# A decoder layer on one core: out-projection tiles started before the last scan unit, LayerNorm by batch, and K projected ahead of x's transposes

**Profiler page.** The page is one execution under the profiler, slowest core; times in us unless marked ns, Lnnn a source line. Parts: engine busy times, 40 slices in busy tenths (PEclk is TensorE's granted clock), DMA queues, the critical chain, the costliest instruction groups (busy, mean ns, idle before and its releaser), DMA issues.

```text
span 570.7 us, 7623 instructions
## 1 busy us (share of the span) xinstructions
PE 520.0 (91%) x2948; PEld 292.2 (51%) x2951; DVE 453.9 (80%) x597; ACT 356.4 (62%) x444; POOL 58.9 (10%) x63
## 2 busy tenths in 40 slices
PE   5798898999797999999999999999999999996554
PEld 3344676777684544544544445464554454454323
DVE  4597377976366789988988998946999999968986
ACT  1677666575015566666566567526877978738864
POOL 4000022533420000000000000000001010002212
PEclk9899889999799999999999999999999999998767
DMA  5305410002300000000000000204000000000001
GB/s 152 147 13 101 86 38 20 20 1 75 93 21 18 20 20 19 1 18 20 1 20 20 20 1 18 65 0 167 2 19 20 1 0 1 1 1 0 20 19 37
DMA packets 25508, 18.71 MB, mean 33 GB/s; under 512 B 3968, under 2 KB 24368, under 8 KB 25472
## 3 DMA queue, kind: packets, MB, share of 16 engines
q1 hardware_dynamic: 25472, 18.23, 11.6%
HBM read 16.58 MB, written 1.25 MB: 31 GB/s over the span
## 4 chain that ended last, share of the span: by engine, by line
PE 76%; DVE 12%; ACT 7%; issue 3%; DMA 1%; POOL 0%; POOLq 0%; ACTq 0%; DVEq 0%
PE ps L1503 20%; PE ps L1491 16%; PE ps L1453 12%; PE ps L1338 7%; PE ps L1536 4%; PE ps L1427 3%; PE ps L1512 2%; PE ps L1294 2%; PE ps L1382 1%; DVE fs L1145 1%; PE ps L1391 1%; DVE xc L789 1%; PE ps L1352 1%; DMA x_in<-in_x_dram 1%; PE ps L1399 1%
## 5 line engine op out<-in xcount | busy, mean ns | idle before, releaser
L581 ACT ACTIVATE e_buf<-ps,m_bias 128x1024 f32<-128x1024 f32 x128 | 135.9, 1112 | 68.6 <-PE ps L1491 68.4
L1503 PE MATMUL ps<-e_buf,v_all 128*64 128x512 f32 x512 | 123.7, 604 | 0.0
L953 DVE TENSOR_SCALAR e_buf<-e_buf 128x2048 f32<-128x2048 f32 x64 | 78.2, 1222 | 30.8 <-ACT e_buf L581 30.7
L964 DVE TENSOR_TENSOR e_sum<-e_sum,e_buf 128x2048 f32<-128x2048 f32 x31 | 70.8, 2282 | 0.0
L1503 PEld LDWEIGHTS ps<-e_buf,v_all 128*64 128x64 f32 x512 | 31.3, 136 | 60.3 <-issue 60.0
L1491 PE MATMUL ps<-q_hi,k_hi 64*128 64x512 f32 x256 | 57.6, 446 | 2.6 <-DVE xt_lo L904 1.9
L1491 PE MATMUL ps<-q_hi,k_lo 64*128 64x512 f32 x256 | 50.5, 390 | 0.0
L1491 PE MATMUL ps<-q_lo,k_hi 64*128 64x512 f32 x256 | 50.4, 389 | 0.0
L1491 PEld LDWEIGHTS ps<-q_hi,k_hi 64*128 64x128 f32 x256 | 24.0, 183 | 51.4 <-issue 44.8
L1294 PE MATMUL ps<-x_t,w_t 128*128 128x512 f32 x72 | 35.2, 634 | 4.4 <-ACT w_t L463 4.4
L517 ACT ACTIVATE v_all<-ps 128x512 f32<-128x512 f32 x32 | 19.0, 598 | 30.2 <-PE ps L1338 30.2
(11 more groups left out here) (220 smaller groups left out, 947.7 us busy)
## 6 DMA issues: line engine op xcount, KB each, us to landing
ctx_raw<-in_ctx_dram SPq DMA_DIRECT2D x8, 256.0 KB, 3.2
w_raw<-in_L_xattn_Wq_dram SPq DMA_DIRECT2D x16, 128.0 KB, 2.3
w_raw<-in_L_xattn_Wkv_dram SPq DMA_DIRECT2D x16, 128.0 KB, 2.3
wf_raw<-in_L_ffn_w_dram SPq DMA_DIRECT2D x2, 1024.0 KB, 7.3
x_in<-in_x_dram SPq DMA_DIRECT2D x1, 1024.0 KB, 5.9
w_rows<-in_L_attn_W_in_dram SPq DMA_DIRECT2D x2, 512.0 KB, 4.4
wv_raw<-in_L_xattn_Wkv_dram SPq DMA_DIRECT2D x1, 1024.0 KB, 12.3
cd_late<-ac_dram SPq DMA_DIRECT2D x4, 256.0 KB, 8.4
```

What stands on the lines that cost most here:

```text
L581: act.activation(e_buf[:, u % SLOTS, t], ps[:, 2 * t:2 * t + 2], ACT.Exp, bias=m_bias[:, col:col + 1], scale=AD ** -0.5).then_inc(e_done, 1)
L953: dve.tensor_scalar(e, e, E_LO, E_HI, ALU.max, ALU.min).then_inc(clip_done, 1)
L964: dve.tensor_tensor(e_sum[:], e_sum[:], e_buf[:, u % SLOTS], ALU.add).then_inc(sum_done, 1)
L1503: mm = pe.matmul(ps[AD * h:AD * (h + 1), 4 + g % 2], v_all[:, JT * b + jt, p * P + AD * h:p * P + AD * (h + 1)], e_buf[:, u % SLOTS, t, h] ...
```

**Old kernel.**

| | before |
|---|---|
| median of 3 runs | 571.58 us (570.97 to 575.47) |
| the profiled execution's own time | 572.39 us |
| span of the profile | 570.7 us |
| mean granted TensorE clock | 0.96 |
| PE busy | 520.0 us (91%) |
| PEld busy | 292.2 us (51%) |
| DVE busy | 453.9 us (80%) |
| ACT busy | 356.4 us (62%) |
| POOL busy | 58.9 us (10%) |

**Computes.**

```python
# x (2, 512, 256), ctx (2, 1024, 256); 16 heads of 32 in the scan, 16 heads of 64 in the attention
def mamba(u):                                  # state space layer, inner width 512
    z, xBC, dt = split(u @ W_in.T)
    x, Bm, Cm = split(silu(conv(xBC)))         # 4 taps along the sequence
    y = ssd_scan(x, softplus(dt + dt_bias), -exp(A_log), Bm, Cm, D)
    yg = y * silu(z)
    yn = yg * rsqrt(mean(yg * yg, -1) + 1e-5) * norm_w
    return yn @ W_out.T                        # out-projection, 512 -> 256
x = layernorm(x + mamba(x))
q, k, v = x @ Wq, *split(ctx @ Wkv)            # 16 heads
sim = clip(where(mask, q @ k.T * 0.125, -max), -5, 5)
x = layernorm(x + softmax(sim) @ v @ Wo + bo)
x = layernorm(x + bitlinear(gelu(bitlinear(x, w1, b1)), w2, b2))   # quantized feed-forward
```

**Patch.** TensorE projects token tiles 0 and 1 ahead of the last unit's `chunk_out`, and the others behind it, each waiting for its own unit to be gated. The sums of squares, their means and their roots are made for each batch by itself; batch 1's sums stand between tiles 6 and 7. On GpSimd the root of batch 0 stands ahead of the last unit's squares, and the lower half of the first pair's weights moves from GpSimd to VectorE (`weights_lower(0)`). VectorE does batch 0's residual, moments and variances ahead of batch 1's mean squares. The first pair's K is projected ahead of batch 0's transposes, on ScalarE and VectorE too its halves come ahead of those of x, and the wait for all lower halves of x moves behind `scores(0)`. The PSUM banks of x's transposes become 1, 2, 4 and 5. Two semaphores (`ln2_r`, `f_r`) are merged into `tok_r`, with their waits renumbered; that part isn't shown.

```diff
@@ -258,7 +258,7 @@
         PROJ_STEPS, PROJ_BANKS = (0, 1, None, 2), (7, 7, 6)
 
         BT = TT // B
-        X1_BANKS = (1, 2, 3, 4)
+        X1_BANKS = (1, 2, 4, 5)
         TILE_BANKS = (0, 2, 5)
         EARLY = PAIRS - 2
 
@@ -396,17 +396,16 @@
                 pool.wait_ge(sq_step, 3 * n + 2)
                 pool.tensor_tensor(sq_t[:, 0], sq_t[:, 0], sq_t[:, 1], ALU.add).then_inc(sq_step, 1)
 
-            for n in range(UNITS):
+            def scan_root(b):
+                cols = slice(BT * b, BT * (b + 1))
+                pool.wait_ge(ss_done, b + 1)
+                pool.tensor_tensor(r_tok[:, cols], ss[:, cols], half[:, cols], ALU.pow).then_inc(r_done, 1)
+
+            for n in range(UNITS - 1):
                 squares(n)
-
-
-            pool.wait_ge(ss_done, 1)
-            pool.tensor_tensor(r_tok, ss, half[:], ALU.pow).then_inc(r_done, 1)
-            def split(g):
-                pool.wait_ge(w_hi_done, g + 1)
-                pool.tensor_tensor(w_lo[:, g], w_raw[:], w_hi[:, g].bitcast(F32), ALU.subtract).then_inc(w_done, 1)
-
-            split(0)
+            scan_root(0)
+            squares(UNITS - 1)
+            scan_root(1)
             for b in range(B):
                 cols = slice(BT * b, BT * (b + 1))
                 pool.wait_ge(ln_var, b + 1)
@@ -562,10 +561,10 @@
                 act.activation(xt_hi[:, :, 2 * P * g:2 * P * (g + 1)], ps[:, X1_BANKS[g]].rearrange("p (k r) -> p k r", k=DK), ACT.Copy).then_inc(xt1_hi, 1)
 
             split(0)
+            for n in range(1, 3):
+                upper(0, 0, n, 7 - n, n - 1)
             for g in range(BT // 2):
                 x1_upper(g)
-            for n in range(1, 3):
-                upper(0, 0, n, 7 - n, n - 1)
             upper(0, 0, 0, 7, 2)
             for g in range(BT // 2, TT // 2):
                 x1_upper(g)
@@ -905,32 +904,55 @@
                                   ALU.subtract).then_inc(xt1_lo, 1)
 
 
-            dve.wait_ge(ss_pe, 1)
-            dve.tensor_scalar(ss, ps[:, 0, 0:TT], 1.0 / DI, EPS, ALU.mult, ALU.add).then_inc(ss_done, 1)
+            def mean_squares(b):
+                cols = slice(BT * b, BT * (b + 1))
+                dve.wait_ge(ss_pe, b + 1)
+                dve.tensor_scalar(ss[:, cols], ps[:, 0, cols], 1.0 / DI, EPS, ALU.mult, ALU.add).then_inc(ss_done, 1)
+
+            def scan_sums(tiles):
+                for i in tiles:
+                    dve.wait_ge(op_pe, i // 2 + 1)
+                    dve.wait_ge(r_done, i // BT + 1)
+                    dve.scalar_tensor_tensor(out=x1[:, i], in0=ps[:, 1 + i // 2, (i % 2) * D:(i % 2 + 1) * D],
+                                             scalar=r_tok[:, i:i + 1], in1=x1[:, i], op0=ALU.mult, op1=ALU.add).then_inc(ln_sum, 1)
+
+            def scan_moments(tiles):
+                for i in tiles:
+                    dve.wait_ge(ln_sum, i + 1)
+                    dve.bn_stats(bn6[:, i], x1[:, i]).then_inc(ln_step, 1)
+
+            def scan_variances(b):
+                tiles, cols = range(BT * b, BT * (b + 1)), slice(BT * b, BT * (b + 1))
+                for i in tiles:
+                    dve.wait_ge(ln_step, BT * b + i + 1)
+                    dve.bn_aggr(mv[:, i], bn6[:, i]).then_inc(ln_step, 1)
+                dve.wait_ge(ln_step, 2 * BT * (b + 1))
+                dve.tensor_scalar(ln_v[:, cols], mv[:, cols, 1], EPS, None, ALU.add).then_inc(ln_var, 1)
+
+            def scan_norms(b):
+                dve.wait_ge(ln_r, b + 1)
+                for i in range(BT * b, BT * (b + 1)):
+                    dve.tensor_scalar(x1[:, i], x1[:, i], mv[:, i, 0:1], ln_rstd[:, i:i + 1], ALU.subtract, ALU.mult).then_inc(x1_done, 1)
+
+            def weights_lower(g):
+                dve.wait_ge(w_hi_done, g + 1)
+                dve.tensor_tensor(w_lo[:, g % 2], w_raw[:], w_hi[:, g % 2].bitcast(F32), ALU.subtract).then_inc(w_done, 1)
+
+            mean_squares(0)
+            dve.wait_ge(ld_x, 32)
+            scan_sums(range(BT))
+            scan_moments(range(BT))
+            scan_variances(0)
+            weights_lower(0)
+            mean_squares(1)
             dve.wait_ge(ld_mask, 16)
             dve.tensor_copy(m_f[:], m_raw[:].bitcast(U8)).then_inc(m_step, 1)
-            dve.wait_ge(r_done, 1)
-            dve.wait_ge(ld_x, 32)
-            for b in range(B):
-                tiles, cols, step = range(BT * b, BT * (b + 1)), slice(BT * b, BT * (b + 1)), 2 * BT * b
-                for i in tiles:
-                    dve.wait_ge(op_pe, i // 2 + 1)
-                    dve.scalar_tensor_tensor(out=x1[:, i], in0=ps[:, 1 + i // 2, (i % 2) * D:(i % 2 + 1) * D],
-                                             scalar=r_tok[:, i:i + 1], in1=x1[:, i], op0=ALU.mult, op1=ALU.add).then_inc(ln_step, 1)
-                for i in tiles:
-                    dve.wait_ge(ln_step, step + i + 1)
-                    dve.bn_stats(bn6[:, i], x1[:, i]).then_inc(ln_step, 1)
-                for i in tiles:
-                    dve.wait_ge(ln_step, step + BT + i + 1)
-                    dve.bn_aggr(mv[:, i], bn6[:, i]).then_inc(ln_step, 1)
-                dve.wait_ge(ln_step, 3 * BT * (b + 1))
-                dve.tensor_scalar(ln_v[:, cols], mv[:, cols, 1], EPS, None, ALU.add).then_inc(ln_var, 1)
-                if b == 1:
-                    for g in range(BT // 2):
-                        x1_rests(g)
-                dve.wait_ge(ln_r, b + 1)
-                for i in tiles:
-                    dve.tensor_scalar(x1[:, i], x1[:, i], mv[:, i, 0:1], ln_rstd[:, i:i + 1], ALU.subtract, ALU.mult).then_inc(x1_done, 1)
+            scan_norms(0)
+            scan_sums(range(BT, BT + 2))
+            scan_moments(range(BT, BT + 2))
+            scan_sums(range(BT + 2, TT))
+            scan_moments(range(BT + 2, TT))
+            scan_variances(1)
 
             def lower(g, i, n, bank=7, at=None):
                 dve.wait_ge(qk_hi, 3 * g + (n if at is None else at) + 1)
@@ -941,6 +963,9 @@
 
             for n in range(1, 3):
                 lower(0, 0, n, 7 - n, n - 1)
+            for g in range(BT // 2):
+                x1_rests(g)
+            scan_norms(1)
             lower(0, 0, 0, 7, 2)
 
             dve.wait_ge(m_pe, 1)
@@ -968,10 +993,6 @@
                 if g:
                     dve.wait_ge(den_done, g)
                 dve.tensor_tensor(e_tot[:], e_sum[:, 0], e_sum[:, 1], ALU.add).then_inc(sum_done, 1)
-
-            def weights_lower(g):
-                dve.wait_ge(w_hi_done, g + 1)
-                dve.tensor_tensor(w_lo[:, g % 2], w_raw[:], w_hi[:, g % 2].bitcast(F32), ALU.subtract).then_inc(w_done, 1)
 
             def norm(g):
                 dve.wait_ge(r0_done, g + 1)
@@ -1414,20 +1435,39 @@
                     chunk_out(n - 1)
                 values(4 * n + 2)
                 values(4 * n + 3)
-            chunk_out(UNITS - 1)
-
-            pe.wait_ge(y_gated, UNITS)
-            for i in range(TT):
-                if i == 1:
-                    pe.wait_ge(sq_step, 3 * UNITS)
-                    for n in range(TT):
-                        mm = pe.matmul(ps[:, 0, n:n + 1], zs[:, 0, n * P:(n + 1) * P], ones[:, 0:1], start=True, stop=True)
-                    mm.then_inc(ss_pe, 1)
+
+            def out_tile(i):
+                b, c = divmod(i, NCH)
+                pe.wait_ge(y_gated, B * c + b + 1)
                 for t in range(CT):
                     mm = pe.matmul(ps[:, 1 + i // 2, (i % 2) * D:(i % 2 + 1) * D], xc[:, t, i * P:(i + 1) * P], wo_t[:, t],
                                    start=t == 0, stop=t == CT - 1)
                 if i % 2:
                     mm.then_inc(op_pe, 1)
+
+            def square_sums(b):
+                pe.wait_ge(sq_step, 3 * (UNITS - 1 + b))
+                if b:
+                    pe.wait_ge(ss_done, 1)
+                for i in range(BT * b, BT * (b + 1)):
+                    mm = pe.matmul(ps[:, 0, i:i + 1], zs[:, 0, i * P:(i + 1) * P], ones[:, 0:1], start=True, stop=True)
+                mm.then_inc(ss_pe, 1)
+
+            pe.wait_ge(seg_read, 2 * UNITS)
+            out_tile(0)
+            out_tile(1)
+            chunk_out(UNITS - 1)
+            square_sums(0)
+            pe.wait_ge(xdt_done, UNITS)
+            out_tile(2)
+            out_tile(3)
+            pe.wait_ge(y_read, CT * UNITS)
+            out_tile(4)
+            out_tile(5)
+            pe.wait_ge(st_done, NCH - 1)
+            out_tile(6)
+            square_sums(1)
+            out_tile(7)
 
             PARTS = ((0, 0), (0, 1), (1, 0))
 
@@ -1464,12 +1504,13 @@
 
             pe.wait_ge(m_step, 1)
             pe.transpose(ps[:, 0, 0:MT], m_f[:], ident[0:MT, 0:MT]).then_inc(m_pe, 1)
+            for n in range(1, 3):
+                project(0, 0, 0, n, 7 - n, True)
             for g in range(BT // 2):
                 x1_transposed(g)
-            for n in range(1, 3):
-                project(0, 0, 0, n, 7 - n, True)
             pe.wait_ge(xt1_lo, BT // 2)
```

(21 more changed lines are left out.)

**Outcome.** Faster: a run takes 0.76% less time than it did.

| | before | after |
|---|---|---|
| median | 571.58 us | 568.29 us (564.9 to 570.03, 11 runs) |
| ratio to before, 95% interval | | 0.9924 (0.9904 to 0.9944) |
| the profiled execution's own time | 572.39 us | 568.50 us |
| span of the profile | 570.7 us | 566.8 us |
| mean granted TensorE clock | 0.96 | 0.965 |

The kernel became 0.8% faster by the ratio; the medians of the 11 runs each differ by 3.3 us. The spans differ by 3.9 us. To see where, both traces are cut at two marks: the end of the values' projection, from which on TensorE's program differs, and the first exponential of the attention, from which on it is the same again.

The account below looks back on a forecast made before the run. It took the stretch from the scan's end to the first scores, where no engine is busy throughout, as what the change shortens. Of 3.3 us gained, or about 1 with a halved clock, it took 2: 571.6 - 2 = 569.6 us, range 567.0 to 572.3.

Parts of the forecast that it names:

- Three losses on TensorE would go: Out-projection: the 2.12 us wait before the last unit, the 1.95 us wait behind it and the first tile's extra 2.0 us go.
- The 0.80: Granted TensorE clock before the change, in the stretch where the out-projection's first tile took 3.78 us.
- That isn't the gain.: Out-projection's end near 160.6 us in place of 166.9 was not counted as the gain.
- the chain of roots: Scan roots, then batch 0's LayerNorm root on GpSimd: batch 0's norms near 163 us, about 2 us earlier.
- Batch 0's LayerNorm root waits behind both scan roots: On GpSimd; the second scan root waits for sums near 159 us, putting batch 0's norms near 163 us.
- TensorE would idle some 4.5 us ahead of Q's projection, and the clock might fall: Idle after the first transposes; a halved clock would cost Q 1.4 us and transposes and scores about 1 us.
- First scores 3.3 us earlier, about 1 if the clock fell, 2 taken: Start of attention: first scores near 172 us from 175.26; about 1 us left with a halved clock; 2 us taken.
- two branches: Ahead of the first scores: 3.3 us gained, or about 1 us left if the clock halves in TensorE's idle gap.

**Why the prediction was right, and where it missed.**

The prediction was 569.6 us with 567.0 to 572.3, and the time is 568.29 us.

**The main cause.** The kernel is faster because TensorE projects two token tiles while VectorE still weights the last unit's decays, and so neither waits there nor falls to half clock behind the wait (granted clock 1.00 from 146 to 152 us, where it had been 0.50 to 0.52). With these two tiles alone put back the kernel took 573.99 us (ratio to before 1.0039, 1.0017 to 1.0062), and the stage between the end of the values' projection and the first exponential took 36.50 us in place of 31.56. Of the 5.5 us by which TensorE's last sums of squares came later, 2.2 were the wait and 3.3 the half clock. With only the out-projection's new order put into the kernel before, it took 566.83 us (ratio 0.9926, 0.9902 to 0.9950), and the stage 29.90 us in place of 33.79.

**Three losses on TensorE would go.** Right. The two waits of 2.12 and 1.95 us and the slow first tile went. The out-projection ended 17.8 us behind the values' projection in place of 24.4, 6.5 us sooner where 6.3 had been forecast (the three losses as priced add up to 6.1). The 0.80 by which the prediction judged the first tile is a mean over 140 to 150 us; the tile itself ran at 0.50.

**"That isn't the gain."** This step failed in its weight. The end of the tiles was set aside as off the path, and the gain sought in the chain of roots. But the second scan root waits for sums that stand behind the seventh tile, as the prediction itself said, so wait and half clock reach the path through these sums: putting the two tiles back cost the stage 4.9 us, more than the whole change gained.

**Batch 0's LayerNorm root waits behind both scan roots.** Right. Its norms were forecast near 163 us, 2 us sooner than before. They ended at 161.04 us, 19.7 us behind the values' projection in place of 22.7, so 3.0 us sooner. What the root's place costs had no price: its input was ready at 154.1 us and it began at 158.6. With this root ahead of the second scan root the stage took 27.75 us and the kernel 564.51 us: 3.8 us that the change leaves lying, by the stage and by the medians.

**TensorE would idle some 4.5 us ahead of Q's projection, and the clock might fall.** It did. TensorE waited 3.69 us, the granted clock went to 0.50, and Q took 2.93 us where it takes 1.66 at full clock. The Trainium skill, in "TensorE: Matmul & The Clock Gate", section "What's actually happening", states two rates, 1.2 GHz for an idle and 2.4 GHz for a busy array. This trace agrees: its stretches are at 0.50 and at 1.00, and the same matmul starts 0.43 us behind the one before it at the lower level and 0.23 us at the higher.

**First scores 3.3 us earlier, about 1 if the clock fell, 2 taken.** Measured: 2.7 us on the scores and 2.2 on the first exponential, counted from the values' projection. The 2 us lie midway between two branches, and the clock did fall, so by its own branch the prediction should have said about 1. That the middle came near was partly luck: Q began 25.5 us behind the values' projection where 26.7 had been reckoned, 1.2 us sooner, and from Q's start to the first scores it took 4.6 us, where 2.8 had been reckoned at full clock and 2.4 more if it fell.

**The other parts.** The prediction gave K's new place and the split into batches no price of their own. K ahead of the transposes cost 3.0 us of the stage: with K behind them again it took 28.54 us, and the kernel 565.85 us, a median 2.4 us lower. K's lower halves (1.2 us on VectorE) stand ahead of x's, on which Q waits, and with K done TensorE has nothing to do in that wait. The batches gained nothing that shows: with one pass of sums and one root the stage took 31.15 us and the kernel 567.16 us. With the wait for x's lower halves ahead of the first scores again the stage took 0.65 us more and the median was 2.3 us higher, so what that move gives isn't settled. These sizes don't add up to the change, since the fall of the clock ahead of Q comes with some combinations and not with others. The weights' lower half on VectorE, the new PSUM banks and the wait ahead of batch 1's transposes were not taken back in any run; the first took 0.69 us at 153.99 us, just before VectorE stood idle for 2.70 us.

**What stays open.** The measured ratio of 0.9924 is 4.3 us (3.2 to 5.5), the stage of the two profiles gives 2.2. In the profiles 1.2 of the rest lies ahead of the changed code and 0.5 behind it. The part ahead follows the granted clock in code that the change leaves as it was. In three profiles with a clock of 1.00 from 20 to 90 us the values' projection ended at 138.3, 138.4 and 138.5 us. The kernels before and after both had 0.94 from 20 to 50 us; then the one before had 0.91 up to 90 us and ended the projection at 142.5, and the one after 0.83 up to 70 us and ended it at 141.4. So the 1.2 us are within what one profile varies. Whether such differences even out over the 11 runs was not tried; the 5.1 us between the fastest and the slowest of them go with mean granted clocks of 0.975 and 0.965.

**What to carry to other kernels.**

Work put into a wait on TensorE pays twice where the clock falls behind that wait: here the wait was 2.2 us, and filling it brought TensorE's last sums 5.5 us forward. For each small operation on GpSimd or VectorE that a result waits for, ask what stands ahead of it in that engine's order: one root whose place was behind a root that needed TensorE's last sums cost 3.8 us. Filler work (here K's projection) belongs into the wait right ahead of the operation that the chain waits for. Done earlier, it only leaves that wait empty and longer: 3.69 us in place of 1.16.
